# One of four sets of chunks summed by f32 one-hots and f32 products, in the first graph's sums

## The chip, the cores and the metric

The kernel runs on one core of a Trainium2 chip. Its engines are TensorE (PE in the profile), VectorE (DVE), ScalarE (ACT), GpSimd (POOL) and SyncE (SP); each works through its own list of instructions and waits on semaphores that other engines raise. The metric is the device time of one execution, in microseconds (us).

## The reference, cut to what matters

The program is four layers over one x of 6250 nodes by 256 features: a graph layer, a layer of eight experts, a second graph layer, and an attention layer with experts. The change touches the first layer's edge sums:

```python
sums = jax.ops.segment_sum(edge_attr, src, num_segments=n)
counts = jax.ops.segment_sum(jnp.ones((edge_attr.shape[0],), edge_attr.dtype), src, num_segments=n)
edge_attr_agg = sums / jnp.maximum(counts, 1.0)[:, None]
combined = jnp.concatenate([x, edge_attr_agg, u_expanded], axis=1)
```

There are 100,000 edges with 64 f32 attributes each; `src` holds the node to which each edge belongs, in no order.

## The kernel before, in words

**Sorting on the chip.** Nodes are grouped in buckets of 128. DVE and ACT work out, for every edge, a place in a list in which the edges of a bucket stand together, padded to chunks of 128 edges. GpSimd then scatters the records (64 attributes, the node's number within its bucket, a 1 for the count: A0 = 66 f32 values) to memory by 782 indirect transfers of 128 records each (L814, `rec<-rD`). The edges are taken in three parts (PARTS) of 136, 442 and 204 such columns, which give 192, 512 and 256 chunks, 960 in all.

**Reading back.** ACT issues the transfers that bring the sorted records into the ring `oring` (L1698), 8 chunks at a time. The ring holds four such sets (SETS = 4, SC = 8). A set's transfer waits until TensorE has finished the last use of its place (`s_mm[s]`), and the transfers of a part wait until that part's scatters have all been done (`s_sc`).

**The sums.** A chunk's sum is one product: a one-hot matrix of 128 edges by 128 nodes of the bucket, as weights, times the records. TensorE adds it into the bucket's place in banks 1 to 7 of PSUM, an address that it loads from `off0` for each set (L1880). The products are in bf16 and yet exact: DVE splits every f32 attribute in three pieces, the upper half of its bits read in place as bf16 (`record16`), and two remainders, and TensorE makes three products a chunk (L1887 to L1889). For each set DVE has three instructions: the first remainder `rest1` (L1169), the eight one-hots `ohb` at once in bf16 (L1170), and the second remainder `rest2` (L1173), which waits for the two before it. The one-hots and remainders of a set stand in half `s % 2` of their buffers, so that sets 0 and 2 share one half and sets 1 and 3 the other. Ahead of L1169 DVE therefore waits for the products of set `(s + 2) % 4` (L1166).

**Two calls.** One turn of the loop is four sets, 32 chunks. The first call (`make_onehots0(0, CH0[2])` on DVE, `sum_records0` on TensorE) does parts one and two in 22 turns. DVE then copies the sums out of PSUM (L1185), TensorE clears the seven banks (L1876), and the second call does the third part in 8 turns, after which DVE adds the sums to those of before (L1189). The dense stage (layers one and two, 13 groups of 512 nodes) follows.

**Beside it.** GpSimd goes on scattering through the whole stage: first the rest of the first graph's records, then the second graph's. SyncE feeds it, and loads x into SBUF when the last columns of the first graph have been staged.

Of the kernel before, what the change touches and what calls it, by code (L numbers as in the profile page):

```python
# [23 lines left out]
ALU = mybir.AluOpType  # L24
# [5 lines left out]
P = 128  # L30
# [49 lines left out]
def build(nc, t, out):  # L80
# [4 lines left out]
    EA = t["edge_attr_64"].shape[1]  # L85
# [13 lines left out]
    A0 = EA + 2  # L99
# [3 lines left out]
    SC = 8  # L103
# [7 lines left out]
    SETS = 4  # L111
# [33 lines left out]
    with ctx:  # L145
        def sb(name, shape, dt=F32):
            return ctx.enter_context(nc.sbuf_tensor(name, shape, dt))

        def sem(name):
            return ctx.enter_context(nc.semaphore(name))  # L150
# [91 lines left out]
        oring = rS.take(SETS * SC, A0)  # L242
# [14 lines left out]
        rH = Region("rH", 8 * W)  # L257
        HB = rH.take(8, W)
        rH.restart()
        iota_c = rH.take(CMAX)  # L260
        brow = rH.take(CMAX, rows=1)
        brow2 = rH.take(CMAX, rows=1)
        gw1u = rH.take(GH)
# [52 lines left out]
        iota = sb("iota", [P, P])  # L316
# [43 lines left out]
        sumbank0, sumbank = psum[:, 512:], psum[:, 6 * 512:]  # L360
# [48 lines left out]
        at = 0  # L409
# [54 lines left out]
        s_oh = [sem(f"onehots0_{q}") for q in range(SETS)]  # L464
        s_mm = [sem(f"chunk_sums0_{q}") for q in range(SETS)]
# [70 lines left out]
        FREE = 1  # L536
# [317 lines left out]
        def _(v):  # L854
# [305 lines left out]
            def make_onehots0(first, last):  # L1160

                done = first // (SETS * SC)
                with v.Fori(0, (last - first) // (SETS * SC)) as i:
                    for s in range(SETS):
                        v.wait_ge(s_bld[s], i * 16 + (16 * done + 16))
                        v.wait_ge(s_mm[(s + 2) % SETS], i * SC + (done * SC + (SC if s >= 2 else 0) + FREE))  # L1166
                        v.sem_inc(s_vpass, 1)
                        part, half = slice(s * SC, (s + 1) * SC), slice(s % 2 * SC, (s % 2 + 1) * SC)
                        v.tensor_tensor(rest1[:, half, :], oring[:, part, 0:EA], record16[:, part, 0:EA], ALU.subtract).then_inc(s_oh[s], 1)  # L1169
                        v.tensor_tensor(ohb[:, half, :], iotab[:].unsqueeze(1).broadcast_to([P, SC, P]), record16[:, part, EA:EA + 1].broadcast_to([P, SC, P]), ALU.is_equal).then_inc(s_oh[s], 1)  # L1170
                        v.wait_ge(s_oh[s], i * 3 + (done * 3 + 2))
                        v.sem_inc(s_vpass, 1)
                        v.tensor_tensor(rest2[:, half, :], rest1[:, half, :], rest1_16[:, half, :], ALU.subtract).then_inc(s_oh[s], 1)  # L1173
                for s in range(SETS):
                    v.wait_ge(s_mm[s], last // SETS + FREE)

            def sums0():

                for b in range(-(-TILES // PB0)):
                    a, z = b * PB0, min((b + 1) * PB0, TILES)  # L1180
                    yield acc0[:, a:z, :], bank[1 + b][:, 0:(z - a) * A0].rearrange("p (t w) -> p t w", w=A0)

            make_onehots0(0, CH0[2])
            for into, sums_ in sums0():
                d.add(v.tensor_copy(into, sums_))  # L1185
            signal(s_sum0)
            make_onehots0(CH0[2], CH0[3])
            for into, sums_ in sums0():
                d.add(v.tensor_tensor(into, into, sums_, ALU.add))  # L1189
# [632 lines left out]
        def _(pe):  # L1822
# [50 lines left out]
            def sum_records0(first, last):  # L1873

                for b in range(1, 8):
                    pe.matmul(bank[b], zero_l0, zero_r0, start=True, stop=False, skip_group_check=True)  # L1876
                done = first // (SETS * SC)
                with pe.Fori(0, (last - first) // (SETS * SC)) as i:
                    for s in range(SETS):
                        _, at = nc.values_load_multi_w_load_instructions(off0[:, bass.ds(i * (SETS * SC) + (first + s * SC), SC)], engines=PE_ONLY, min_val=0, max_val=7 * 512 - A0, skip_runtime_bounds_check_because=CLAMPED)  # L1880
                        pe.wait_ge(s_bld[s], i * 16 + (16 * done + 16))
                        pe.sem_inc(s_ppass, 1)
                        pe.wait_ge(s_oh[s], i * 3 + (done * 3 + 3))
                        pe.sem_inc(s_ppass, 1)
                        for c in range(SC):
                            n, u = s * SC + c, s % 2 * SC + c
                            pe.matmul(sumbank0[:, bass.ds(at[c], A0)], ohb[:, u, :], record16[:, n, :], start=False, stop=False, skip_group_check=True)  # L1887
                            pe.matmul(sumbank0[:, bass.ds(at[c], EA)], ohb[:, u, :], rest1_16[:, u, :], start=False, stop=False, skip_group_check=True)
                            pe.matmul(sumbank0[:, bass.ds(at[c], EA)], ohb[:, u, :], rest2_16[:, u, :], start=False, stop=False, skip_group_check=True).then_inc(s_mm[s], 1)  # L1889

            pe.wait_ge(s_par, 2)
            pe.wait_ge(s_xl3, 1)
            sum_records0(0, CH0[2])
            pe.wait_ge(s_sum0, 1)
            sum_records0(CH0[2], CH0[3])

            def turn(source, banks, j0=0):
# [256 lines left out]
```

## Time and profile before

| | |
|---|---|
| Time, median of 3 runs | 5562.64 us (5559.17 to 5563.71) |
| The profiled execution | 5563.95 us |
| Its span, first to last instruction | 5562.2 us |
| Mean granted TensorE clock | 0.870 |
| First call of the sums | about 887 to 1122 us |
| Second call of the sums | about 1127 to 1215 us |

The span is divided among stages that have different limits. A busy share over the whole span tells little about one of them; the rows below are therefore taken from the stage's own stretch of time, in us from the span's start. The granted clock is a share of 2.4 GHz, so 0.50 is 1.2 GHz.

### The profile page before, as it was taken

How to read it: one execution, taken by the hardware profiler on the slowest of the kernel's cores; microseconds unless marked ns; L12 is line 12 of the kernel's file. 1: busy time of each engine (PE TensorE's matmuls, PEld its weight loads, DVE VectorE, ACT ScalarE, POOL GpSimd, SP SyncE). 2: the span in 40 equal slices, each digit the busy share in tenths (PEclk: the TensorE clock that was granted, in tenths of full speed). 3: DMA queues.
4: the chain of work that ended last, by engine and by line, in shares of the span. 5: the costliest groups of instructions: out<-in, count | busy, mean ns of one | idle time of the engine just before them, and what ended most of it. 6: DMA issues, size and time to landing. Idle time of an engine off the chain costs nothing.

```text
span 5562.2 us, 87099 instructions
## 1 busy us (share of the span) xinstructions
PE 3959.8 (71%) x21884; PEld 2621.4 (47%) x21885; DVE 3095.8 (56%) x8575; ACT 1680.3 (30%) x2884; POOL 3962.6 (71%) x4121
## 2 busy tenths in 40 slices
PE   0000096569999999999867676665778888888870
PEld 0000044545555555555555555554545555555650
DVE  7789878972332333323366666664744444444448
ACT  4886471002222222222211111110334434333330
POOL 2777777777777777777477777777777777777770
PEclk9999996568999999999988878887688898988875
DMA  8232425720000000000033333335021111111126
GB/s 290 51 56 52 123 49 126 194 74 7 7 11 7 7 7 6 10 6 6 27 103 103 103 102 104 103 103 111 2 27 28 28 32 28 30 30 30 30 53 217
DMA packets 498007, 345.16 MB, mean 62 GB/s; under 512 B 369848, under 2 KB 417358, under 8 KB 495598
## 3 DMA queue, kind: packets, MB, share of 16 engines
q0 software_dynamic: 144768, 148.57, 12.4%
q1 hardware_dynamic: 303416, 114.45, 8.2%
q10 hardware_dynamic: 49718, 81.13, 4.5%
q14 instruction: 87, 0.71, 0.0%
q8 instruction: 18, 0.29, 0.0%
HBM read 233.46 MB, written 109.57 MB: 62 GB/s over the span
## 4 chain that ended last, share of the span: by engine, by line
PE 37%; issue 18%; POOL 18%; DVE 15%; DMA 6%; ACT 3%; DVEq 1%; ACTq 1%; POOLq 0%; SPq 0%
PE psum L1918 14%; POOL rD L850 9%; PE psum L1932 9%; POOL rH L838 6%; PE psum L1854 4%; PE psum L2007 4%; DMA rH<-xl,mring 3%; POOL rec L814 3%; DMA rD<-gat,mring 2%; DVE rO L1170 2%; PE psum L2081 2%; DVE rX L997 1%; ACT rB L1624 1%; DVE rS L1169 1%; DVE rX L1600 1%
## 5 line engine op out<-in xcount | busy, mean ns | idle before, releaser
L814 POOL DMA_INDIRECT rec<-pring,iring x1422 | 1366.9, 961 | 439.2 <-issue 439.2
L850 POOL DMA_INDIRECT rD<-gat,mring x1072 | 1019.3, 951 | 349.5 <-issue 338.3
L838 POOL DMA_INDIRECT rH<-xl,mring x832 | 800.5, 962 | 327.2 <-issue 298.0
L814 POOL DMA_INDIRECT rec<-rD,iring x782 | 773.1, 989 | 342.7 <-issue 237.4
L2007 PE MATMUL psum<-rO,rH 128*128 128x128 f32 x3328 | 544.3, 332 | 336.0 <-DMA rH<-xl,mring 274.2
L2007 PEld LDWEIGHTS psum<-rO,rH 128*128 128x128 f32 x3328 | 504.9, 240 | 380.8 <-issue 245.9
L1228 DVE SCALAR_TENSOR_TENSOR rX<-psum,gate,rX 128x256 f32 (+1 forms) x416 | 181.2, 479 | 782.7 <-PE psum L1932 777.0
L1707 ACT ACTIVATE rH<-psum,bnf 128x512 f32<-128x512 f32 x416 | 323.7, 778 | 879.3 <-PE psum L1918 879.3
L1331 DVE TENSOR_TENSOR rB<-rB,psum 128x256 f32 x832 | 350.6, 421 | 344.3 <-PE psum L2007 232.8
L2081 PE MATMUL psum<-rB,rS 128*128 x832 | 482.0, 720 | 4.4 <-issue 4.4
L2089 PE MATMUL psum<-rS,rH 128*128 128x256 f32 x1664 | 421.1, 410 | 3.1 <-DVE ham L1466 3.0
L1918 PE MATMUL psum<-rH,rB 128*128 128x512 f32 x832 | 403.1, 630 | 0.9 <-ACT rH L1707 0.9
L1932 PE MATMUL psum<-rB,rH 128*128 128x256 f32 x1664 | 376.2, 379 | 0.9 <-ACT rH L1707 0.9
L1918 PE MATMUL psum<-rS,rB 128*128 128x512 f32 x832 | 375.7, 594 | 1.4 <-DVE rS L1282 1.4
L2089 PEld LDWEIGHTS psum<-rS,rH 128*128 128x128 f32 x1664 | 335.0, 206 | 60.9 <-issue 6.2
L1932 PEld LDWEIGHTS psum<-rB,rH 128*128 128x128 f32 x1664 | 316.1, 190 | 88.6 <-issue 49.3
L990 DVE TENSOR_TENSOR_SCAN psum<-rX,rE,psum 128x136 f32<-128x136 f32 (+4 forms) x250 | 319.2, 1292 | 46.4 <-ACT rX L1639 37.6
L1679 ACT ACTIVATE rS<-rS 128x128 f16<-128x128 f16 x192 | 75.9, 395 | 883.1 <-DVE rS L1101 883.0
L1826 PE MATMUL psum<-ones,rE 128*50 128x1 f32 x10 | 1.6, 230 | 449.5 <-DVEq L864 449.5
L1484 DVE TENSOR_REDUCE rD<-psum 128x64 f32<-128x192 f32 x134 | 47.8, 357 | 414.9 <-DMA rD<-gat,mring 257.2
L2117 PE MATMUL psum<-rD,rO 128*128 128x20 bf16 x3216 | 139.5, 176 | 172.3 <-DVEq L864 172.0
L1887 PE MATMUL psum<-rS,rO 128*128 128x66 bf16 x960 | 162.1, 240 | 131.8 <-DVE rO L1173 130.7
(311 smaller groups left out, 6968.3 us busy)
## 6 DMA issues: line engine op xcount, KB each, us to landing
rec<-rB SPq DMA_DIRECT2D x60, 528.0 KB, 14.8
rS<-rec ACTq DMA_DIRECT2D x120, 264.0 KB
rB<-experts_out SPq DMA_DIRECT2D x13, 2048.0 KB, 10.5
rD<-in_edge_attr SPq DMA_DIRECT2D x45, 544.0 KB
rec<-pring,iring POOLq DMA_INDIRECT x1422
rD<-gat,mring POOLq DMA_INDIRECT x1072
rH<-xl,mring POOLq DMA_INDIRECT x832
experts_out<-ham ACTq DMA_DIRECT2D x52, 256.0 KB
```

The lines of the kernel that those rows point to most:

```text
L814: pool.indirect_dma_start(into, bass.IndirectOffsetOnAxis(ap=iring[:, s, c:c + 1], axis=0), record, None).then_inc(s_sc[s], 16)
L838: pool.indirect_dma_start(rows1[:, s * SC + c, :], None, xl_d[:], bass.IndirectOffsetOnAxis(ap=mring[:, s, c * R1:c * R1 + 1], axis=0)).th ...
L850: pool.indirect_dma_start(r2[:, s, c * GW:(c + 1) * GW], None, gat_d[:], bass.IndirectOffsetOnAxis(ap=mring[:, s, c * R2:c * R2 + 1], axis ...
L990: v.tensor_tensor_scan(cums[j % 3][:, 0:T], masks[j][:, a:z], zeros[:, 0:T], start, ALU.add, ALU.add).then_inc(s_scan, 1)
L1331: d.add(v.tensor_tensor(a, a, sums_, ALU.add))
L1707: a.activation(into, bank[4 + hidden % 2], func, bias=bias, scale=scale).then_inc(s_hr, 1)
L1854: mm = pe.matmul(psum[:, c:z], value[:, j, :], where_[:, j, c:z], start=False, stop=False, skip_group_check=True)
L1918: mm = pe.matmul(bank[4 + hidden % 2], w_, x_, start=(n == 0), stop=(n == len(products) - 1))
L1932: mm = pe.matmul(bank[6 + b][:, j * D:(j + 1) * D], x_, w_, start=(n == 0), stop=(n == len(ps) - 1))
L2007: mm = pe.matmul(bank[4 + p_ % 4][:, at:at + P], rows1[:, s * SC + c, k * P:(k + 1) * P], oh[:, s * SC + c, :], start=True, stop=True)
L2081: mm = pe.matmul(bank[3 + u % 2], FW1[:, e, k, m * P:(m + 1) * P], big[:, k, bass.ds(past(g, W, 0), W)], start=(k == 0), stop=(k == KD - 1))
L2089: mm = pe.matmul(bank[5][:, j * D:(j + 1) * D], HB[:, (e % 2) * KF + k, (2 * m + j) * P:(2 * m + j + 1) * P], FW2[:, e, k, :], start=(k == ...
```

## The change

Set 3 of each turn is summed in f32. DVE makes its eight one-hots one by one in f32, each by comparing `iota` with the node's number in the record, into a buffer of its own, `oh32`, which lies over `iota_c`, done with by then. It makes no remainders for this set. TensorE multiplies each one-hot with the f32 record in `oring`: one product a chunk, with a wait for the chunk's one-hot ahead of it. Sets 0 to 2 stay as they were, but since set 3 no longer uses the second half of the bf16 buffers, set 1 waits for its own products of the turn before, and set 3 likewise; set 0 still waits for set 2's, and set 2 for set 0's.

```diff
+        oh32 = rH.ap[:, 0:SC * P].rearrange("p (c n) -> p c n", n=P)
...
                     for s in range(SETS):
                         v.wait_ge(s_bld[s], i * 16 + (16 * done + 16))
-                        v.wait_ge(s_mm[(s + 2) % SETS], i * SC + (done * SC + (SC if s >= 2 else 0) + FREE))
+                        before_ = (2, 1, 0, 3)[s]
+                        v.wait_ge(s_mm[before_], i * SC + (done * SC + (SC if before_ < s else 0) + FREE))
                         v.sem_inc(s_vpass, 1)
+                        if s == SETS - 1:
+                            for c in range(SC):
+                                v.tensor_scalar(oh32[:, c, :], iota[:], oring[:, s * SC + c, EA:EA + 1], None, ALU.is_equal).then_inc(s_oh[s], 1)
+                            continue
                         part, half = slice(s * SC, (s + 1) * SC), slice(s % 2 * SC, (s % 2 + 1) * SC)
...
                         pe.sem_inc(s_ppass, 1)
+                        if s == SETS - 1:
+                            for c in range(SC):
+                                pe.wait_ge(s_oh[s], i * SC + (done * SC + c + 1))
+                                pe.matmul(sumbank0[:, bass.ds(at[c], A0)], oh32[:, c, :], oring[:, s * SC + c, :], start=False, stop=False, skip_group_check=True).then_inc(s_mm[s], 1)
+                            continue
                         pe.wait_ge(s_oh[s], i * 3 + (done * 3 + 3))
```

On DVE the turn of the loop read as follows from set 2 on (`rS` is `rest1`, made from `oring`; `rO` holds the bf16 one-hots and `rest2`):

```order
400 L1169 TENSOR_TENSOR rS<-rS 128x512
401 L1170 TENSOR_TENSOR rO<-iotab,rS 128x1024
402 L1173 TENSOR_TENSOR rO<-rS 128x512
403 L1169 TENSOR_TENSOR rS<-rS 128x512
404 L1170 TENSOR_TENSOR rO<-iotab,rS 128x1024
405 L1173 TENSOR_TENSOR rO<-rS 128x512
406 L1163 REGISTER_ALU
407 L1163 COMPARE_AND_BRANCH
```

and reads now, with line numbers of the changed kernel (`rH` holds `oh32`, and the `rS` that it is made from is `oring`):

```order
400 L1175 TENSOR_TENSOR rS<-rS 128x512
401 L1176 TENSOR_TENSOR rO<-iotab,rS 128x1024
402 L1179 TENSOR_TENSOR rO<-rS 128x512
403 L1172 TENSOR_SCALAR rH<-iota,rS 128x128 x8
404 L1164 REGISTER_ALU
405 L1164 COMPARE_AND_BRANCH
```

The three instructions of set 3 have gone and the eight one-hots stand in their place, between set 2's last remainder and the branch to the next turn.

## Rows read from the trace of the kernel before

**Rows 1.** The page, part 1: TensorE's busy time, share of the span, instructions.

```profile
PE 3959.8 (71%) x21884; PEld 2621.4 (47%) x21885; DVE 3095.8 (56%) x8575; ACT 1680.3 (30%) x2884; POOL 3962.6 (71%) x4121
```

**Rows 2.** Windows: stretch, length, busy us (instructions) by engine, PEclk, DMA share, GB/s.

```profile
887.00:1086.00 199.00, 117.58 (x1804) 101.05 (x1805) 183.08 (x227) 0.00 (x0) 152.04 (x155) 0.52 0.62 151
1126.00:1215.00 89.00, 54.53 (x782) 44.69 (x782) 78.07 (x97) 0.00 (x0) 68.01 (x69) 0.56 0.37 95
```

**Rows 3.** Waits, 886 to 1216 us: who for whom, us in total, times, longest.

```profile
PE psum L1887 <- DVE rO L1173: 130.7, 116, 2.3
...
DVE rS L1169 <- PE psum L1889: 9.0, 2, 4.9
...
DVE rS L1169 <- DMA rS<-rec: 1.4, 2, 1.1
```

**Rows 4.** Timeline inside the first call: start, us, engine, line, operation [idle before].

```profile
1002.45 0.69 DVE L1169 TENSOR_TENSOR rS<-rS 128x512 f32<-128x512 f32 x1
...
1002.86 0.23 PE L1887 MATMUL psum<-rS,rO 128*128 128x66 bf16 x1 [1.14 <-DVE rO L1173]
...
1004.09 0.24 PE L1889 MATMUL psum<-rO 128*128 128x64 bf16 x1
...
1004.41 0.69 DVE L1173 TENSOR_TENSOR rO<-rS 128x512 f32<-128x512 f32 x1
1005.02 0.68 DVE L1169 TENSOR_TENSOR rS<-rS 128x512 f32<-128x512 f32 x1
...
1005.40 0.23 PE L1887 MATMUL psum<-rS,rO 128*128 128x66 bf16 x1 [1.07 <-DVE rO L1173]
```

**Rows 5.** Timeline around the seam of the two calls; the clearing from the chain.

```profile
1120.71 0.96 POOL L814 DMA_INDIRECT rec<-rD,iring  x1 [0.31 <-issue]
...
1122.21 3.91 DVE L1185 COPY rS<-psum 128x462 f32<-128x462 f32 x7 [1.93 <-PE psum L1889]
...
1123.26 1.91 ACTq L1698 DMA_DIRECT2D rS<-rec  x4
...
1126.23 8.83 PE psum L1876 x14
...
1126.64 0.69 DVE L1169 TENSOR_TENSOR rS<-rS 128x512 f32<-128x512 f32 x1 [0.52 <-DVE rS L1185]
...
1135.96 0.69 DVE L1169 TENSOR_TENSOR rS<-rS 128x512 f32<-128x512 f32 x1 [4.08 <-PE psum L1889]
```

**Rows 6.** Timeline of DVE, later stages: one-hots of 128 columns, 16 in a row.

```profile
4513.44 3.23 DVE L1475 TENSOR_SCALAR rO<-iota,mring 128x128 bf16<-128x128 f32 x16 [0.32 <-DVE rD L875]
...
3010.71 4.19 DVE L1317 TENSOR_SCALAR rO<-iota,mring 128x128 f32<-128x128 f32 x16 [0.70 <-DVE rB L1331]
```

**Rows 7.** Timeline of PE after the clearing, at full clock: end of set 0, set 1.

```profile
1135.61 0.19 PE L1889 MATMUL psum<-rO 128*128 128x64 bf16 x1
1136.34 0.20 PE L1887 MATMUL psum<-rS,rO 128*128 128x66 bf16 x1 [0.54 <-issue]
...
1137.31 0.19 PE L1889 MATMUL psum<-rO 128*128 128x64 bf16 x1
```

**Rows 8.** Timeline of PE: f32 products in rows of 16; PE's window (busy, PEclk).

```profile
3971.14 3.60 PE L2053 MATMUL psum<-wg,rD 128*128 128x16 f32 x16 [1.18 <-ACT rD L1766]
...
3971.00:3975.00 4.00, 3.86 (x18) 0.50 0.02 1
...
3002.15 3.56 PE L2007 MATMUL psum<-rO,rH 128*128 128x128 f32 x16 [2.82 <-DMA rH<-xl,mring]
```

**Rows 9.** Windows of POOL: stretch, length, busy (scatters), PEclk, DMA share, GB/s.

```profile
690.00:860.00 170.00, 127.77 (x121) 1.00 0.28 55
895.00:1120.00 225.00, 171.95 (x175) 0.51 0.69 179
```

**Rows 10.** Timeline of DVE at the end of the second call.

```profile
1215.26 3.91 DVE L1189 TENSOR_TENSOR rS<-rS,psum 128x462 f32<-128x462 f32 x7 [1.90 <-PE psum L1889]
```

**Rows 11.** Timeline of POOL: the first gather of the next stage.

```profile
2773.84 0.98 POOL L838 DMA_INDIRECT rH<-xl,mring  x1 [49.78 <-issue]
```

## The prediction, made before the changed kernel ran

> **What bounds the kernel now.** The page comes first. TensorE is the busiest engine of the whole program [rows 1], but that is an average over stages, so the stage of the change is read by itself. The windows show it from 887 to 1215 us [rows 2]: DVE is busy for 183 of 199 us in the first 22 turns, TensorE for 118 of them, at a granted clock of 0.52. The waits say the same [rows 3]: PE waited 130.7 us for L1173 of DVE in 116 places, DVE waited 9.0 us for PE in two. The timeline gives the beat [rows 4]: from one L1169 to the next 2.57 us, L1173 of a set 1.96 us after its L1169, PE's first product 0.99 us after L1173 starts (1005.40 less 1004.41), and its 24 products take 1.47 us (1002.86 to 1004.33). A turn of four sets is 10.28 us, and all of it is DVE.
>
> The seam between the two calls is what decides, and the timeline around 1122 us shows it [rows 5]. ACT may read the third part's records only when all 782 scatters of the first graph have been done. GpSimd starts the last of them at 1120.71, ACT issues its four read-backs at 1123.26, and DVE starts the third part at 1126.64. DVE's copy of the earlier sums starts at 1122.21. So the scatters and the first 22 turns end together today, within 1.5 us. Each scatter takes 0.96 us and 0.31 between, whatever DVE does. Work saved in the first 22 turns can't bring the third part forward: it only makes DVE wait for GpSimd.
>
> What it can do is give PE time to clear its banks. That takes 8.83 us from 1126.23 and begins only after the copy, so DVE, with two sets of one-hots made, stood still for 4.08 us until 1135.96 [rows 5].
>
> **The change, step by step.** *DVE, set 3.* Three instructions, 2.57 us of the beat, go; eight one-hots come, f32 from f32, one comparison each. The nearest row writes bf16 from the same f32 iota, 16 in 3.23 us, 0.20 each; the row that writes f32 has a second pointer operand and takes 4.19 us for 16, 0.26 each [rows 6]. I take 0.20, since operation and operand count are those: 1.6 us for eight, 2.1 at most. The next L1169 could then start 0.61 + 1.6 = 2.2 us after L1173 of set 2 (call this moment T), where it now starts at T + 3.18.
>
> *The wait in front of set 0.* Set 0 writes the half that set 2's products read, and waits for them. They start at T + 0.99 and end at T + 2.46. From PE's last product of a set to the waiting DVE instruction the seam shows 0.16 us (1135.80 to 1135.96) [rows 5, 7]. So set 0 starts at T + 2.62, not at 2.2: a wait of 0.4 us that isn't there today, with all of DVE's next turn behind it. The turn becomes 2.57 + 2.57 + 1.96 + 2.62 = 9.72 us, 0.56 less than 10.28. Without that wait it would be 9.32, 0.96 less.
>
> *PE, set 3.* 24 bf16 products (1.47 us) go, 8 f32 ones of 66 columns come. At the granted clock of this stage, 0.50, f32 products of 16 columns with their weights ran 16 in 3.60 us, 0.225 each; f32 products of 128 columns ran 16 in 3.56 at full clock, 0.22 each, so by estimate 0.44 at half [rows 8]. For 66 columns, half of 128, I take 0.225; the bounds are 0.225 and 0.44. PE starts set 3 at T + 2.46 plus 0.5 (between sets without a wait it stood 0.54 us [rows 7]) and ends it at T + 4.8. It could start set 0 at T + 5.3; DVE has that ready at T + 2.62 + 1.96 + 0.99 = T + 5.6. PE's longer set is hidden behind DVE by 0.3 us.
>
> *Set 1* no longer waits for set 3's products but for its own of the turn before, long done: nothing. *The read-back transfers* wait for PE's last product of their set. Today DVE waited 1.4 us for them in two places [rows 3], both while x is loaded, after 1086 us. Shorter turns take 0.56 us from their margin: perhaps 1 to 3 us more waiting in the first part, where it costs nothing.
>
> *The seam.* The first 22 turns end 22 x 0.56 = 12.3 us earlier. The copy starts near 1110, the clearing 4.0 us after it, and ends near 1123, before PE needs its banks at about 1126.3 + 2.95 = 1129. The stall of 4.08 us goes. It begins to come back when the first part saves less than about 6 us. The third part starts at 1126.64 or a little sooner (the copy ended only at 1126.12; records issued at 1123.26 may be there before that): 0 to 0.9, I take 0.3.
>
> *GpSimd's scatters.* Between 690 and 860 us, where DVE works mostly on one-source instructions such as these one-hots, 121 scatters took 170 us, 1.405 each; in the first part 175 took 225, 1.286; undisturbed they take 0.96 + 0.31 = 1.27 [rows 5, 9]. The new bursts fill 1.6 of 9.72 us, 16%. Upper end: 0.139 (1.405 less 1.266) x 16% x some 165 scatters of the first part = 3.6 us. Lower end: 0, or 0.9 us gained, because a quarter of what costs 0.02 per scatter now is removed. I take 1.5 us later.
>
> *The third part.* Seven turns save 0.56 each, 3.9 us. The last set ends at T + 4.8 instead of T + 0.61 + 1.96 + 0.99 + 1.47 = T + 5.03: 0.2. The stage now ends with the additions at 1215.26 [rows 10].
>
> *After the stage.* The dense stage is a chain of TensorE work and moves as a whole. GpSimd idled 49.78 us ahead of its first gather of the next stage [rows 11], so its scatters don't hold that back.
>
> The sum: 4.1 (clearing hidden) + 3.9 + 0.2 (third part) + 0.3 (start) less 1.5 (scatters) = 7.0 us. The profiled execution took 5563.95 us, so 5557.0; it stands 1.3 above the median of 5562.64, so I forecast 5556. About 0.2% (11 us) is what a measurement of this kernel can tell from no change, and this lies inside it.
>
> **The rivals.**
>
> *The scatters are held by the one-hots (slower).* If every burst held GpSimd for its whole length, the last scatter would be 22 x 1.6 = 35 us late, and the third part with it: 5563.95 - 8.5 + 35 = 5590, some 5589 against the median. It decides from a delay of about 20 us on, 0.9 us per burst. Against it: the stretch of 690 to 860 us, full of such instructions, has 0.14 us per scatter and no more [rows 9]. The Trainium skill, in "SBUF — State Buffer", section "Who interferes with whom", says that DVE in a two-port mode and GpSimd exclude each other and that the second to issue fully blocks, and that tensor_scalar has such a mode. By that rule the 35 us would be possible; the trace shows a delay of the kind, a tenth of the size. Chance 3%.
>
> *TensorE becomes the bound (slower).* With 0.44 us per f32 product set 3 ends at T + 6.5, set 0 at T + 6.5 + 0.54 + 1.47 = T + 8.5, DVE's set 2 starts 0.16 later and the turn is 10.65 us, 0.37 longer than today. The first part ends 8 us later, the third loses 2.6 and 1.5 at its end: 12 us, 5575. It decides from 0.40 us per product on. Chance 5%.
>
> *The granted clock rises (faster).* PE's products fill 57% of a turn (4 x 1.47 of 10.28 us) at a granted clock of about 0.5 [rows 2, 4]; they will fill 64% (3 x 1.47 + 1.8 of 9.72). At full clock a set took 1.16 us, paced by its register work (1136.34 to 1137.50) [rows 7]. Set 0 then starts at T + 2.31, the turn is 9.41 us, 0.87 less: 7 x 0.87 = 6.1, and set 3 ends near T + 2.9, 2.1 sooner. The sum is 4.1 + 6.1 + 2.1 + 0.3 - 1.5 = 11.1 us: 5552. Chance 14%, half of it beyond the 0.2%.
>
> *All thirty turns count (faster).* If the third part weren't tied to the scatters: 30 x 0.56 = 16.8 us, 5546. The order at the seam speaks against it [rows 5]. Chance 3%.
>
> *Nothing is gained.* The first part saves too little to hide the clearing (transfers late, or the register work of PE in the way), and the turn in the third part is no shorter: 5563. Chance 10%.
>
> The forecast itself has 62%, by its bounds from 5551 (0.96 less per turn, no late scatters) to 5561 (one-hots at 0.26, scatters 3.6 late, start as now). The last 3% is for later stages that fall otherwise in the clock's changes.
>
> **How the numbers follow.** 5556 is the likeliest case. The range of 5550 to 5565 takes in the risen clock and the case of no gain, and leaves out both slower rivals and the one of thirty turns. Faster by over 0.2%: half of the clock's 14, 3 of the thirty turns, some 5 at the edge of the forecast: 0.15. Slower: 3 + 5, and little else: 0.08. Within 0.2%: 0.77.
>
> **What would show it.** Right: eight one-hots at about 0.20 us apart; DVE waiting some 0.3 to 0.4 us for PE ahead of set 0 in each turn; turns of 9.7 us; DVE idle for 8 to 12 us between the copy and the third part, waiting for the read-back; the clearing over before 1125; no stall of 4 us after it; the last scatter at 1120 to 1124 us; the additions starting near 1208. Wrong: the last scatter after 1130, turns over 10.2 us, PE waited for in more than set 0, or the third part starting near 1115.

## The result, and the profile after

| | before | after |
|---|---|---|
| Time, median | 5563.15 us (5559.17 to 5565.75, 6 runs) | 5581.33 us (5573.86 to 5590.65, 6 runs) |
| Ratio of times | | 1.0035, interval 1.0022 to 1.0048 |
| Profiled execution, its span | 5563.95, 5562.2 us | 5590.12, 5588.1 us |
| Mean granted clock | 0.870 | 0.870 |

The changed kernel is slower by 0.35%. The prediction was 5556 us within 5550 to 5565: wrong in its sign, and outside its range. The spans differ by 25.9 us, the medians by 18.2.

**The page, part 1** of the changed kernel, answers to [rows 1]:

```profile
PE 4009.0 (72%) x21644; PEld 2681.0 (48%) x21645; DVE 3070.6 (55%) x8725; ACT 1681.4 (30%) x2884; POOL 4000.2 (72%) x4121
```

DVE is busy for 25 us less. POOL, with the same 4121 instructions, is busy for 38 us more. **The windows** of the changed kernel answer to [rows 2]; the columns are the same:

```profile
887.00:1086.00 199.00, 154.28 (x1673) 140.09 (x1673) 171.44 (x324) 0.00 (x0) 157.06 (x138) 0.53 0.62 147
```

In these 199 us POOL gets 138 scatters done where 155 were done before, and is busy for longer with them. **The windows of POOL** of the changed kernel say it in two stretches, as [rows 9] did:

```profile
690.00:860.00 170.00, 127.27 (x120) 1.00 0.28 56
895.00:1120.00 225.00, 177.48 (x157) 0.52 0.64 158
```

Ahead of the sums nothing changed (120 for 121). During them 157 scatters are done in 225 us, not 175. **The timeline at the seam** of the changed kernel, the answer to [rows 5] and [rows 10]:

```profile
1120.16 3.92 DVE L1191 COPY rS<-psum 128x462 f32<-128x462 f32 x7 [4.01 <-PE psum L1892]
...
1144.90 0.96 POOL L815 DMA_INDIRECT rec<-rD,iring  x1 [0.31 <-issue]
...
1150.55 0.69 DVE L1175 TENSOR_TENSOR rS<-rS 128x512 f32<-128x512 f32 x1 [26.47 <-DMA rS<-rec]
...
1235.38 3.91 DVE L1195 TENSOR_TENSOR rS<-rS,psum 128x462 f32<-128x462 f32 x7 [4.57 <-PE psum L1892]
```

Read it from the second row. The last scatter of the first graph starts at 1144.90, 24.2 us later than before (1120.71). The third part waits for it and starts 23.9 us later (1150.55 for 1126.64), after DVE has stood idle for 26.47 us. The third part itself takes 84.83 us where it took 88.62, since the stall of 4.08 us behind the clearing is gone. So the stage ends 20.1 us later (1235.38 for 1215.26).

From there to the end of the span it was 4346.9 us before and is 4352.7 now. In the profiles of the experiments below, none of which touches those later stages, the same stretch takes between 4337.8 and 4349.2. The missing 5.8 us have no cause in this change that a row shows; the 20.1 are the change's. They fit the medians, which differ by 18.2: the profiled execution of the changed kernel lies 8.8 us above its median, that of the kernel before 0.8.

### The profile page after: what moved, and what is told of

Read it like the earlier page. It is cut to its first block, busy times and chain, and to the rows that moved or that the text cites. A ratio compares the mean times of both kernels' runs of the same rounds, so it can differ in the third digit from the quotient of the medians.

```text
span 5588.1 us, 86949 instructions
## 1 busy us (share of the span) xinstructions
PE 4009.0 (72%) x21644; PEld 2681.0 (48%) x21645; DVE 3070.6 (55%) x8725; ACT 1681.4 (30%) x2884; POOL 4000.2 (72%) x4121
## 4 chain that ended last, share of the span: by engine, by line
PE 32%; POOL 28%; issue 15%; DMA 12%; DVE 9%; SPq 2%; ACT 1%; DVEq 1%; POOLq 0%; ACTq 0%
PE psum L1929 14%; POOL rec L815 12%; POOL rD L851 10%; PE psum L1943 9%; POOL rH L839 6%; PE psum L2018 4%; DMA rH<-xl,mring 3%; DMA rD<-rA 3%; DMA rD<-gat,mring 3%; DMA rec<-rD,iring 2%; PE psum L2092 2%; PE psum L1860 1%; SPq L635 1%; DVE rX L1606 1%; DMA mring<-rec 1%
## 5 line engine op out<-in xcount | busy, mean ns | idle before, releaser
L815 POOL DMA_INDIRECT rec<-rD,iring x782 | 797.0, 1019 | 342.9 <-issue 235.0
L2092 PE MATMUL psum<-rB,rS 128*128 x832 | 470.6, 705 | 4.5 <-issue 4.5
L2128 PEld LDWEIGHTS psum<-rD,rO 128*128 128x128 bf16 x3216 | 130.9, 98 | 262.1 <-issue 257.9
## 6 DMA issues: line engine op xcount, KB each, us to landing
rec<-rB SPq DMA_DIRECT2D x60, 528.0 KB, 15.2
```

What stands on the lines that cost most here:

```text
L815: pool.indirect_dma_start(into, bass.IndirectOffsetOnAxis(ap=iring[:, s, c:c + 1], axis=0), record, None).then_inc(s_sc[s], 16)
L2092: mm = pe.matmul(bank[3 + u % 2], FW1[:, e, k, m * P:(m + 1) * P], big[:, k, bass.ds(past(g, W, 0), W)], start=(k == 0), stop=(k == KD - 1))
L2128: mm = pe.matmul(sumbank[:, bass.ds(at[c], GW)], ohb[:, s * SC + c, :], v3[:, s, n, c * GW:(c + 1) * GW], start=False, stop=False, skip_gr ...
```

## Where the scatters lose their time

**The timeline of POOL and DVE before**, one set of the first call and the start of the next. L1169 and L1173 are the remainders and L1170 the one-hots, all with two inputs in SBUF:

```profile
943.20 0.68 DVE L1169 TENSOR_TENSOR rS<-rS 128x512 f32<-128x512 f32 x1
943.71 1.01 POOL L814 DMA_INDIRECT rec<-rD,iring  x1 [0.30 <-issue]
943.80 1.22 DVE L1170 TENSOR_TENSOR rO<-iotab,rS 128x1024 bf16<-128x1024 bf16 x1
945.02 0.96 POOL L814 DMA_INDIRECT rec<-rD,iring  x1 [0.30 <-issue]
945.17 0.69 DVE L1173 TENSOR_TENSOR rO<-rS 128x512 f32<-128x512 f32 x1
945.78 0.68 DVE L1169 TENSOR_TENSOR rS<-rS 128x512 f32<-128x512 f32 x1
946.29 1.00 POOL L814 DMA_INDIRECT rec<-rD,iring  x1 [0.30 <-issue]
```

The scatter at 943.71 starts while L1169 runs, and takes 1.01 instead of 0.96. The next starts at 945.02, at the moment at which the one-hots end (943.80 + 1.22), and takes 0.96. The one after that falls into L1169 again. Two scatters per set, in step with DVE, at a price of 0.04 us for the pair.

**The same timeline in the changed kernel** (L1175 and L1179 are the remainders, L1176 the bf16 one-hots, L1172 the eight f32 ones):

```profile
942.68 1.22 DVE L1176 TENSOR_TENSOR rO<-iotab,rS 128x1024 bf16<-128x1024 bf16 x1
943.15 1.59 POOL L815 DMA_INDIRECT rec<-rD,iring  x1 [0.30 <-issue]
944.05 0.69 DVE L1179 TENSOR_TENSOR rO<-rS 128x512 f32<-128x512 f32 x1
944.66 0.68 DVE L1175 TENSOR_TENSOR rS<-rS 128x512 f32<-128x512 f32 x1
945.04 1.14 POOL L815 DMA_INDIRECT rec<-rD,iring  x1 [0.30 <-issue]
945.26 1.22 DVE L1176 TENSOR_TENSOR rO<-iotab,rS 128x1024 bf16<-128x1024 bf16 x1
946.48 0.96 POOL L815 DMA_INDIRECT rec<-rD,iring  x1 [0.30 <-issue]
...
947.60 0.69 DVE L1175 TENSOR_TENSOR rS<-rS 128x512 f32<-128x512 f32 x1 [0.29 <-PE psum L1900]
947.75 1.38 POOL L815 DMA_INDIRECT rec<-rD,iring  x1 [0.30 <-issue]
...
950.18 1.65 DVE L1172 TENSOR_SCALAR rH<-iota,rS 128x128 f32<-128x128 f32 x8
950.70 0.99 POOL L815 DMA_INDIRECT rec<-rD,iring  x1 [0.30 <-issue]
```

The scatter at 943.15 starts inside the one-hots, which end at 943.90, and ends at 944.74: 0.84 us after them. The one at 945.04 ends at 946.18, 0.84 after L1175's end at 945.34. The one at 947.75 ends at 949.13, 0.84 after L1175's end at 948.29. The one that starts inside the burst of f32 one-hots takes 0.99. Each one-hot of the burst is a short instruction of its own: the eight start some 0.2 us apart.

So there is **a rule** for this stage: a scatter that starts while a remainder or the bf16 one-hots run ends 0.84 us after that instruction; any other takes 0.96, and a little more in the burst. 0.30 lie between scatters. From 900 to 1085 us it gives the length of 143 of 143 scatters of the kernel before within 0.05 us, and of 126 of 128 of the changed one; over both and the first four experiments it is 784 of 791.

The start decides. Of the scatters of the two kernels in this stretch, 95 start between such instructions and have one start while they run. 93 of these take 0.95 to 0.97 us, and the other two had started in a burst.

And two inputs aren't needed. In the kernel before, ahead of the sums, DVE runs instructions with one input of 1072 f16 columns, and they hold a scatter by the same rule: 700.68 + 0.49 + 0.84 is 702.01, and the scatter ends at 702.00. Of 62 scatters that start in one between 690 and 860 us, the rule gives the length of 60 within 0.05 us.

```profile
700.68 0.49 DVE L1102 TENSOR_SCALAR rX<-rX 128x1072 f16<-128x1072 f16 x1
...
700.83 1.17 POOL L814 DMA_INDIRECT rec<-rD,iring  x1 [0.30 <-issue]
```

So do the f32 one-hots, each 0.28 us long by its own record. Of the 23 scatters that start in a burst of the changed kernel between 900 and 1085 us, 22 have within 0.02 us the length by this rule, counted from the end of the one-hot in which they start: 0.96 to 1.06. Short instructions cost little, then, whatever their kind. In this stage it is the long instructions, of 0.69 and 1.22 us, that cost.

With it goes a **count**. Where DVE's turn repeats, so do the places of the scatters in it, and a turn holds a whole number of them (when a turn is disturbed, one more or one less). Before, the turn was 10.30 us and held eight: 1.288 each. Now it is 10.12 (median), set 0 follows the burst and comes out of step, and seven fit: 10.12 / 7 = 1.446, measured 1.450.

Eight undisturbed scatters need 8 x 1.266 = 10.13 us. That is the least that a turn with eight must have, and it isn't enough: the places of DVE's instructions decide too. By estimate, from stepping scatters through a turn by the rule: three bf16 sets that start at 0, 2.58 and 5.52 us, as in the changed kernel, would hold seven even in a turn of 10.30 us; with the third at 5.16 it would be eight.

The Trainium skill has the pairing in "SBUF — State Buffer", section "Who interferes with whom": a DVE instruction with two SBUF inputs contends with a GpSimd instruction that reads SBUF. The trace agrees for these scatters, which read `rD` and `iring`: one that starts during L1175 takes up to 1.38 us instead of 0.96. Its inference that such an instruction doesn't hold up the making of descriptors is neither shown nor refuted here, since no row divides a scatter into reading and making descriptors; the 93 scatters that were not lengthened by an instruction starting after them would fit it.

## The experiments

Three theories were put against each other. **A**: the rule and the count above; it is the rhythm of DVE's long instructions, remainders and bf16 one-hots, that decides. **B**: the bursts of f32 one-hots hold the scatters (the slower rival of the prediction). **C**: TensorE's f32 products hold them. "Per scatter" below is the mean from start to start between 900 and 1085 us; "turn" is the median distance between the first remainders of set 0, in us.

**e1_no_onehots**, on the changed kernel.

```diff
-                            for c in range(SC):
-                                v.tensor_scalar(oh32[:, c, :], iota[:], oring[...], None, ALU.is_equal).then_inc(s_oh[s], 1)
...
-                                pe.wait_ge(s_oh[s], i * SC + (done * SC + c + 1))
```

> The changed kernel, but DVE makes no one-hots for set 3 (TensorE multiplies with what stands in the buffer, so set 3's sums are left out in effect). DVE's three bf16 sets and their beat stay as they were, since set 0 waits for TensorE and not for the one-hots. Theory A (the beat): a scatter that starts while one of DVE's instructions with two inputs in SBUF (remainders, bf16 one-hots) is running ends 0.84 us after that instruction's end, any other takes 0.96; stepping scatters through the changed kernel's turn of 10.11 us by that rule gives 7 per turn, 1.44 us each. Expected: turn 10.1, 1.43 to 1.44 us per scatter between 900 and 1100 us, last scatter of the first graph near 1145, time near 5585. Theory B (the bursts of one-hots hold the scatters): back to 1.29 us per scatter, last scatter near 1121, time near 5560. Theory C (TensorE's f32 products hold them): 1.43, as A.

Measured: 1.423 per scatter, the turn 10.01, 5575.86 us (1 run). The rule gives 129 of 130 scatters. POOL's window in this kernel, with the columns of [rows 9]:

```profile
900.00:1085.00 185.00, 145.38 (x131) 0.56 0.64 156
```

and its timeline, DVE's set 0 of one turn and the last scatter of the first graph:

```profile
1000.10 0.69 DVE L1173 TENSOR_TENSOR rS<-rS 128x512 f32<-128x512 f32 x1 [1.92 <-PE psum L1897]
...
1140.16 0.96 POOL L815 DMA_INDIRECT rec<-rD,iring  x1 [0.30 <-issue]
```

The burst is gone, DVE idles for 1.92 us in its place, and the scatters are nearly as slow as with it: 131 in this stretch, 129 in the changed kernel, 144 before. Theory B is out as the cause of the loss. The last scatter came at 1140.16, where theory A had expected 1145.

**e2_slower_turn**, on the changed kernel: a small instruction more, ahead of set 2's first remainder.

```diff
+                        if s == 2:
+                            v.memset(gmx[:], 0.0).then_inc(s_vpass, 1)
```

> The changed kernel with one more small DVE instruction (a memset of four columns) ahead of set 2's first remainder, in each turn: DVE does more work, the turn becomes 10.2 to 10.3 us. Theory A: by its rule 7 scatters fit in a turn up to 10.12 us and 8 from 10.13 us on, so from 1.44 to 1.28 us per scatter; last scatter near 1120, third part starting near 1126, the clearing hidden: some 5560 us, 20 below the changed kernel. Theories B and C: 1.43 as before or a little less, last scatter near 1144, 5580 us or more.

Measured: 1.437 per scatter, the turn 10.14; 5580.63 us (5578.53 to 5587.86, 6 runs), 1.0025 of before (1.0013 to 1.0038). DVE's timeline in this kernel:

```profile
1001.09 0.06 DVE L1176 MEMSET gmx<- 128x4 f32 x1 [0.32 <-PE psum L1902]
1001.09 0.69 DVE L1177 TENSOR_TENSOR rS<-rS 128x512 f32<-128x512 f32 x1
...
1011.23 0.06 DVE L1176 MEMSET gmx<- 128x4 f32 x1 [0.63 <-PE psum L1902]
```

The expectation of theory A missed. The clearing of four columns runs beside the remainder behind it (both start at 1001.09), so the turn hardly grew. Nor was its threshold right: at 10.14 the turn is longer than 10.13 us and still holds seven. Counted from set 2, the sets here start at 0, 4.27 and 6.85 of 10.14, and with those places the rule gives 1.448. The run tells nothing against the rule (126 of 128), but against a count that looks at the turn's length alone.

**e3_short_products**, on the changed kernel: set 3's products read the upper halves as bf16.

```diff
-pe.matmul(sumbank0[...], oh32[:, c, :], oring[:, s * SC + c, :], ...)
+pe.matmul(sumbank0[...], oh32_16[:, c, :], record16[:, s * SC + c, :], ...)
```

> The changed kernel, but set 3's eight products read the upper halves of one-hot and record as bf16 (the remainders of set 3's records are left out), so TensorE has no f32 products in the loop; DVE's instructions are those of the changed kernel. Theory A: TensorE no longer delays set 2, turn 9.73 us as the prediction had it, 7 scatters a turn, 1.39 us each, last scatter near 1136. Theory B: 1.43 or more (bursts come closer together), last near 1145. Theory C: 1.29, last near 1121. If the turn is 9.7, the prediction's cost of the f32 products was what made its turn wrong.

Measured: 1.431 per scatter, the turn 9.98, 5577.59 us (1 run). PE's timeline in this kernel:

```profile
1010.37 1.76 PE L1893 MATMUL psum<-rS,rH 128*128 128x66 bf16 x8 [0.59 <-issue]
...
1013.66 0.23 PE L1899 MATMUL psum<-rS,rO 128*128 128x66 bf16 x1 [1.52 <-issue]
```

PE's set takes 1.76 us instead of 3.68, and the scatters are no faster. Theory C is out. The second row matters below: PE idled for 1.52 us ahead of set 0 without waiting for an engine, so even with short products the turn didn't come down to 9.72. Theory A had expected 1.39 per scatter at a turn of 9.73 and a last scatter near 1136; with the turn of 9.98 it was 1.431 (9.98 / 7 = 1.426) and 1141.15. Taken by itself that is as near to theory B's numbers; e1 decides between the two.

**e4_one_remainder_less**, on the kernel *before*: no f32 at all, set 3 only loses its second remainder and third product.

```diff
+                        if s == SETS - 1:
+                            continue
                         v.wait_ge(s_oh[s], ...)
                         v.tensor_tensor(rest2 ...)
```

> The kernel before, all bf16, but set 3 goes without its second remainder: two products a chunk instead of three, one DVE instruction less per turn (the last bits of set 3's attributes are left out). No f32 one-hots, no f32 products: less work on DVE and TensorE than before, and nothing added. Theory A: turn 9.5 us, 7 scatters a turn, 1.35 us each, last scatter near 1131 instead of 1121, time above or near the kernel before. Theories B and C: 1.27 to 1.29, last scatter at 1120 or sooner, time some 5 us below the kernel before.

Measured: 1.395 per scatter, the turn 9.74. POOL's window in this kernel:

```profile
900.00:1085.00 185.00, 144.45 (x134) 0.50 0.66 159
```

and its timeline, the last scatter and the additions:

```profile
1135.93 0.96 POOL L814 DMA_INDIRECT rec<-rD,iring  x1 [0.30 <-issue]
...
1221.24 3.91 DVE L1191 TENSOR_TENSOR rS<-rS,psum 128x462 f32<-128x462 f32 x7 [2.04 <-PE psum L1891]
```

This is the sharpest run for theory A. There is nothing here but less work on DVE and PE. The last scatter comes 15.2 us later than before, and the stage ends 6.0 us later. 9.74 / 7 = 1.391. Theory A had expected a turn of 9.5 and a last scatter near 1131: the turn came out longer, and the seven were right. Its time, 5560.88 us in one run beside a median of 5568.51 of the kernel before on that chip (5559.86 to 5575.61), shows no loss; its later stages took 9 us less than before's, the spread named above.

**e5_beat_restored**, on the changed kernel: two clearings that nobody needs behind the burst, one of them of 828 columns, so that set 0 comes later.

```diff
+                            v.memset(rD.ap[:, 2244:3072], 0.0).then_inc(s_vpass, 1)
+                            v.memset(bank[0][:, 0:272], 0.0).then_inc(s_vpass, 1)
```

> The changed kernel, all of it (bursts of f32 one-hots, f32 products), and behind each burst two memsets of DVE on unused space, about 1 us, so that set 0 starts 3.2 to 3.3 us after set 2's second remainder, as it did before the change: the turn becomes 10.3 to 10.4 us, longer than the changed kernel's 10.1, and the two-input instructions stand where they stood. Theory A (the scatters' pace is set by where DVE's two-input instructions stand): 8 scatters per turn again, 1.29 to 1.30 us each between 900 and 1085 us instead of 1.45; last scatter of the first graph within 3 us of 1121 instead of 1145; time 5560 to 5570, some 15 below the changed kernel although DVE has more to do. Theories B and C (bursts or f32 products hold the scatters): they are all still there, 1.43 or more, last scatter at 1142 or later, 5580 or more.

Measured: 1.315 per scatter, the turn 10.48; 5573.29 us (5569.07 to 5580.19, 10 runs), 1.0013 of before (1.0003 to 1.0022). The timeline of this kernel, DVE behind a burst, and POOL's last scatter:

```profile
1003.17 1.65 DVE L1172 TENSOR_SCALAR rH<-iota,rS 128x128 f32<-128x128 f32 x8
1004.95 0.75 DVE L1173 MEMSET rD<- 128x828 f32 x1
1005.75 0.28 DVE L1174 MEMSET psum<- 128x272 f32 x1
1005.95 0.67 DVE L1177 TENSOR_TENSOR rS<-rS 128x512 f32<-128x512 f32 x1
...
1125.59 0.96 POOL L815 DMA_INDIRECT rec<-rD,iring  x1 [0.31 <-issue]
```

and POOL's window:

```profile
900.00:1085.00 185.00, 142.09 (x141) 0.50 0.64 153
```

More work for nothing on DVE, and the last scatter comes 19.3 us *earlier* than in the changed kernel (1125.59 for 1144.90). Eight fit a turn again: 10.48 / 8 = 1.31. The additions start at 1223.88, 11.5 earlier than in the changed kernel, and the ratio to before is 1.0013 where it was 1.0035; the two intervals touch at 1.0022, so the rows say this more firmly than the times do. The longer turn takes back a part of the gain.

The expectation of theory A was met in kind and missed in size: the turn came out 0.1 us longer than planned, 1.315 is above 1.30, the last scatter came 4.9 us after before's and not within 3, and the time was above 5570. The run changed two things at once, the length of the turn and the places in it: set 2 now starts 5.13 us after set 0, without the wait for PE, where it starts 5.52 after it in the changed kernel. By estimate from the rule, the length alone would not have done it: with the changed kernel's places a turn of 10.48 us would hold seven.

**e6_second_call_only**: the kernel before in parts one and two, the changed code in the third part.

```diff
-            make_onehots0(0, CH0[2])
-            make_onehots0(CH0[2], CH0[3])
+            make_onehots0(0, CH0[2], False)
+            make_onehots0(CH0[2], CH0[3], True)
```

> f32 in the second call alone (8 turns, third part); the first call, beside which the first graph's scatters run, is as before the change. If the loss sits in the scatters ahead of the seam: last scatter at 1121, stage ends within 2 us of the kernel before (turns 0.1 us shorter by TensorE's bound, its last set about 1.7 us later), time within 3 us of the kernel before. If the f32 set costs by itself in the loop: 5568 or more.

Measured: 1.290 per scatter, 5565.01 us (5558.52 to 5577.10, 10 runs), 1.0000 of before (0.9989 to 1.0010). The last scatter and the additions in this kernel:

```profile
1123.25 0.96 POOL L815 DMA_INDIRECT rec<-rD,iring  x1 [0.30 <-issue]
...
1214.43 3.91 DVE L1195 TENSOR_TENSOR rS<-rS,psum 128x462 f32<-128x462 f32 x7 [4.57 <-PE psum L1892]
```

With the first 22 turns as before, the scatters are as before and the loss is gone. What the change earns where nothing hangs on the scatters is small: from the last scatter to the additions 91.2 us instead of 94.5, and 2.5 of these 3.4 us go to a last scatter that came later here. In e7 too, with a first part like before's, it came 2.0 later: that much differs from profile to profile.

**e7_one_call**, on the kernel before: all 30 turns in one call, no f32, no copy and no clearing in the middle.

```diff
-            make_onehots0(0, CH0[2])
+            make_onehots0(0, CH0[3])
...
-            signal(s_sum0)
-            make_onehots0(CH0[2], CH0[3])
-            for into, sums_ in sums0():
-                d.add(v.tensor_tensor(into, into, sums_, ALU.add))
```

> The kernel before, all bf16, without the copy and the clearing between the calls: the sums of all three parts add up in the same banks and are copied once at the end. The third part can't start before its records are back (5.65 us after the last scatter started, in the changed kernel's trace: about 1126.4), but the 4.08 us in which DVE waited for the clearing go: stage ends 4 to 4.5 us sooner, near 1211; 4 us faster than before, if it can be told. Rival: nothing, since something else is late there.

Measured: 5557.15 us (5552.00 to 5568.10, 12 runs), 0.9982 of before (0.9972 to 0.9992). Third part's start and the final copy in this kernel:

```profile
1128.52 0.69 DVE L1169 TENSOR_TENSOR rS<-rS 128x512 f32<-128x512 f32 x1 [8.75 <-DMA rS<-rec]
...
1212.92 3.92 DVE L1185 COPY rS<-psum 128x462 f32<-128x462 f32 x7 [1.90 <-PE psum L1885]
```

This keeps the one gain that the change had at the seam and leaves the beat alone: 1.292 per scatter. Its median is the lowest of this study, with e8's 1.4 us above it. In the stage 2.3 us are gained (1212.92 for 1215.26) where 4 to 4.5 were expected, since the last scatter came at 1122.72, 2.0 later. The medians differ by more, 10 us beside 35 runs of the kernel before with a median of 5567.44; the rest lies in the later stages, unexplained.

**e8_seam_moved**, on e7: parts of 136, 476 and 170 columns, to take away the wait of 8.75 us.

```diff
-    PARTS = [c * 2 * g0.stage for c in (4, 13, 6)]
+    PARTS = [c * 2 * g0.stage for c in (4, 14, 5)]
```

> As one_call, and the second part has 14 units of 34 columns instead of 13, the third 5 instead of 6 (23 and 7 turns, 960 chunks as before), so that DVE is still busy with the second part when the last scatter ends. Expected: no idle stretch of DVE at the seam, stage ends 10 us sooner than before, near 1205; 10 us (0.2%) faster than before. Rival: the second part's slots are ready later and GpSimd starves ahead of it, last scatter 5 to 14 us later, gain gone.

Measured: 5558.50 us (5554.88 to 5564.35, 12 runs), 0.9985 (0.9976 to 0.9994), no better than e7. DVE's first remainder and final copy in this kernel:

```profile
893.42 0.63 DVE L1169 TENSOR_TENSOR rS<-rS 128x512 f32<-128x512 f32 x1
...
1216.97 3.91 DVE L1185 COPY rS<-psum 128x462 f32<-128x462 f32 x7 [1.90 <-PE psum L1885]
```

The stage was expected to end near 1205 and ends at 1216.97. The wait at the seam is gone, and the last scatter isn't late (1119.69), so the expected rival is out too. But the stage starts 6.7 us later (893.42 for 886.75) and its turn is 10.51, with 0.2 us ahead of one first remainder that no row explains. Where that comes from stays open.

All runs side by side; the last column is the turn divided by the whole number of scatters in it:

| kernel | turn | per scatter | turn / n | last scatter | stage's end begins | span behind it |
|---|---|---|---|---|---|---|
| before | 10.30 | 1.288 | /8 = 1.288 | 1120.71 | 1215.26 | 4346.9 |
| after | 10.12 | 1.450 | /7 = 1.446 | 1144.90 | 1235.38 | 4352.7 |
| e1 | 10.01 | 1.423 | /7 = 1.430 | 1140.16 | 1229.86 | 4344.2 |
| e2 | 10.14 | 1.437 | /7 = 1.449 | 1142.96 | 1233.61 | 4349.2 |
| e3 | 9.98 | 1.431 | /7 = 1.426 | 1141.15 | 1228.70 | 4347.1 |
| e4 | 9.74 | 1.395 | /7 = 1.391 | 1135.93 | 1221.24 | 4337.8 |
| e5 | 10.48 | 1.315 | /8 = 1.310 | 1125.59 | 1223.88 | 4347.4 |
| e6 | as before | 1.290 | | 1123.25 | 1214.43 | 4346.3 |
| e7 | as before | 1.292 | | 1122.72 | 1212.92 | 4338.7 |
| e8 | 10.51 | 1.315 | /8 = 1.314 | 1119.69 | 1216.97 | 4344.1 |

## Why the prediction was wrong, step by step

**What bounds the stage: right.** The prediction said that the third part starts with the last scatter and that work saved in the first 22 turns can't bring it forward. Because that held, 24 us of lateness on GpSimd became 24 us at the third part's start.

**GpSimd's scatters: the step that failed.** The prediction gave them 1.5 us, with 3.6 as the most; they came 24.2 us later. Its premise stands in one sentence: "Each scatter takes 0.96 us and 0.31 between, whatever DVE does." That was read from the mean of 1.286 and from the scatters at the seam. In between, every second scatter took 1.00 or 1.01, each time just as it met L1169, and the others started at the very end of L1170. That regularity said that GpSimd ran in step with DVE, and that any other beat would be another price. The prediction looked for the disturbance in the instructions that were added, though what costs is the long ones that stayed. Its price per scatter of 690 to 860 us was no bound: it was the mean over another mixture of instructions, with scatters of 0.96 and of 1.17 us, and the rows of 700 us shown above have the rule in them already.

**The rival of held scatters: the right time by the wrong cause.** It gave 5590 for the profiled execution, which took 5590.12, by a hold of 1.6 us in every burst, at 3%. e1 took every burst away and the scatters stayed slow. That the number fits is luck: its terms were 35 us late and 8.5 back, where 24.2 and 4.1 were measured, and the rest of the match is the 5.8 us of the later stages. Against the median it gave 5589, and 5581.33 was measured. What it had right is the place and the point from which it decides, 20 us.

**DVE, set 3: right.** Eight f32 one-hots in 1.65 us (taken: 1.6). **The wait ahead of set 0: right for this place.** These rows of the changed kernel's timeline show both, and PE's set 3:

```profile
1001.13 0.69 DVE L1179 TENSOR_TENSOR rO<-rS 128x512 f32<-128x512 f32 x1
1001.74 1.65 DVE L1172 TENSOR_SCALAR rH<-iota,rS 128x128 f32<-128x128 f32 x8
1003.74 0.69 DVE L1175 TENSOR_TENSOR rS<-rS 128x512 f32<-128x512 f32 x1 [0.34 <-PE psum L1900]
1004.18 3.68 PE L1892 MATMUL psum<-rS,rH 128*128 128x66 f32 x16 [0.60 <-issue]
...
1007.65 0.26 PE L1898 MATMUL psum<-rS,rO 128*128 128x66 bf16 x1
```

Set 0 starts at T + 2.61 (1003.74 less 1001.13; predicted 2.62), with a wait of 0.34 us for PE.

**PE, set 3: wrong, by a misreading.** The term was 0.225 us per f32 product. Here 8 products stand as 16 records and take 3.68 us, 0.46 each; the row of 16 in 3.60 us [rows 8] was 8 products too. That should have been seen by counting records against the matmuls in the code. It is beyond the prediction's bound of 0.44. The other row of [rows 8], 16 in 3.56 us with 128 columns, was taken to be at full clock and wasn't, as this window of the kernel before shows (granted clock 0.55):

```profile
3002.15:3005.71 3.56, 3.56 (x17) 3.48 (x18) 0.84 (x2) 0.00 (x0) 2.65 (x4) 0.55 0.40 114
```

Read rightly, both rows gave 0.45 us per f32 product near half clock, for 16 columns and for 128.

So the turn became 10.12 us, not 9.72, set 2 waits for PE as well (0.29 us at 947.60), and the copy starts at 1120.16, not near 1110. The rival in which TensorE becomes the bound, 10.65, came out too long: PE took set 0 right behind the f32 products (1004.18 + 3.68 = 1007.86, and set 0's first record is at 1007.65), without the 0.54 us that it had added. e3 shows that the products alone don't make the turn: with short ones it was 9.98.

With this step right the forecast would still have failed. e4, with a turn of 9.74 and PE free, had its last scatter at 1135.93, 15.2 us later than before; by the rule a turn of 9.72 holds seven as well. PE's longer set accounts for no more than the other 9 us of the 24.2.

**The waits of the changed kernel**, 886 to 1236 us, answer to [rows 3]; the columns are the same:

```profile
PE psum L1898 <- DVE rO L1179: 58.6, 34, 21.5
DVE rS L1175 <- DMA rS<-rec: 29.3, 3, 26.5
DVE rS L1175 <- PE psum L1900: 21.5, 49, 4.6
```

DVE waits for PE in 49 places, where it was two.

**The clearing: right.** It no longer stalls the third part. The idle time of DVE ahead of the third part was foretold as 8 to 12 us and is 26.5, by the late scatters.

**The third part: half right.** 3.8 us came back, and no more: the 4.08 of the stall. The 4.1 expected from shorter turns and end were mostly not there; the additions waited 4.57 us for PE, where they waited 1.90. e6 agrees: 3.4 us from the last scatter to the additions.

**The clock's rival: not seen.** The granted clock of the stage stayed at 0.53 (0.52 before), 1.2 GHz for the most part.

**Two slips in the working**, which change neither the forecast nor its failure. In the clock's rival set 3 is said to end near T + 2.9; set 2 alone would end at T + 2.15 there, and with 0.54 between sets and eight products of 0.11 set 3 would end near T + 3.6. And the forecast's upper bound of 5561 comes out near 5559 by its own terms.

Sum by what was measured: 24.2 later by the scatters, 3.8 back in the third part, 0.3 earlier at its start: 20.1 us.

## What to carry to other kernels

Where two engines run beside each other for hundreds of turns and one holds the other, look at where in the turn each instruction of the held engine starts, not at its mean: if the places repeat, the two are in step, and less work on one can cost the other a whole instruction per turn. So before pricing anything else, step the held instructions through the new turn with the rule that the old trace shows, at the places that its holding instructions will have. Undisturbed length times a whole number is only the least that the turn must have: e2 had that and missed. And check the count of a profile's records against the matmuls in the code before taking a price from it, and the granted clock of that very row.

## What the runs showed of the hardware

- A scatter of 128 records that starts while one of these DVE instructions runs ends 0.84 us after it: two-input f32 of 512 columns (0.69 us), two-input bf16 of 1024 columns (1.22 us), one-input f16 of 1072 columns (0.49 us). It was up to 1.59 us long in the rows above instead of 0.96. In a burst of one-input f32 instructions of 0.28 us each it took 0.96 to 1.06, in 22 of 23 cases by the same rule. A DVE instruction with two inputs that starts after the scatter doesn't lengthen it (93 of 95). Nor does a clearing of 828 f32 columns (0.75 us), which has no input: the 16 scatters of e5 that start during one between 900 and 1085 us took 0.95 or 0.96.
- GpSimd and DVE fall in step: 8 scatters per turn of 10.30 us, 7 per turn of 9.74 to 10.14, 8 per turn of 10.48. The places of DVE's long instructions in the turn decide together with its length. With less work on DVE (e4) GpSimd gets slower, 1.288 to 1.395 us per scatter; with idle clearings added (e5) faster, 1.450 to 1.315.
- An f32 product of 128 x 128 weights and 66 columns took 0.46 us at 1.2 GHz, and stands as two records; with 16 columns it took 0.45, and with 128 columns 0.45 at a granted clock of 0.55. Read from the upper halves of the same f32 values as bf16 it took 0.22 (e3, 8 in 1.76 us). Three bf16 products per one-hot, as in the other sets, took 1.47 us for 24.
- A DVE clearing of 4 columns started together with the instruction behind it and added nothing to the turn.
